# A graph layer's last edge pass: one-hots and places handed from VectorE and GpSimd to GpSimd and ScalarE

### What does this kernel compute?

```python
x = x + graph_attention(layernorm(x)) + linear_attention_block(layernorm(x))
x = x + experts(layernorm(x))

# graph_attention, N = 6250 nodes, 100000 edges sorted by dst, 8 heads of 32:
k_e = k[src] + e
v_e = v[src] + e
alpha = jnp.einsum('ehc,ehc->eh', q[dst], k_e) / jnp.sqrt(jnp.float32(OUT_CH))
...
p = jnp.exp(alpha - m[dst])
s = jax.ops.segment_sum(p, dst, num_segments=n)
w = p / (s[dst] + 1e-16)
out = jax.ops.segment_sum(v_e * w[:, :, None], dst, num_segments=n)
```

### Which lines change?

Before: GpSimd subtracts (`placed`), VectorE makes the one-hots of step 0. After: ScalarE computes `place - first node` itself, from the edge table with `jneg` as bias (Identity), six steps ahead, after the one-hot that last used the buffer is done; for that it loads six registers more in each turn, at step 2. GpSimd makes the one-hots of steps 0, 2 and 4 and subtracts nothing; it now waits for the matmul of step k - 6 and for the place. VectorE makes none. The one-hot of ScalarE belongs to the step of its copy (`LAGH = 0`), not to the one two steps back. The copy from the table takes 8 columns, not 9, of each tile. The last turn of ScalarE stands outside the loop. `jneg` is made anew before the pass without the row number that it holds in the pass before. The small table `pick`, used for the chunk ends of the softmax, lies in another region.

```diff
--- before.py
+++ after.py
@@ -62,10 +62,10 @@
 LAGP = 2
 LAGV = 6
 LAG = 2
-LAGH = 2
-BY_DVE = {0: 1}
+LAGH = 0
+LAGT = 2
 BY_ACT = {1: 1, 3: 2, 5: 3}
-BY_POOL = {2: 1, 4: 2}
+BY_POOL = {0: 1, 2: 2, 4: 3}
 KV = 128 + H // 2
 CUTS = (slice(0, 112), slice(112, T))
 WALK = STEPS + LAGQ + SU
@@ -164,7 +164,7 @@
         bo_e = sb("bo_e", [KB, D + 2])
         ends = sb("ends", [128, 8])
         fence = weights[0:H, 12014:12014 + 10 * CH].rearrange("p (k c) -> p k c", k=10)
-        pick = weights[:, 11400:11400 + H + CH + 128]
+        pick = region_r[:, ET * (RW + 2) + R_BO:ET * (RW + 2) + R_BO + H + CH + 128]
         of_head, of_chunk, to_rows = pick[:, 0:H], pick[:, H:H + CH], pick[0:H, H + CH:H + CH + 128]
         ends_c = weights[:, 11600:11600 + 4 * CH].rearrange("p (k c) -> p k c", k=4)
         back_c = weights[:, 11700:11700 + 2 * CH].rearrange("p (k c) -> p k c", k=2)
@@ -348,7 +348,7 @@
 
         meta_ready = sem("meta_ready")
         v_in = [sem(f"v_in{r}") for r in range(R)]
-        hot_dve, hot_act, hot_pool = sem("hot_dve"), sem("hot_act"), sem("hot_pool")
+        hot_act, hot_pool = sem("hot_act"), sem("hot_pool")
         place_ready, pv_ready, sum_done, acc_done = sem("place_ready"), sem("pv_ready"), sem("sum_done"), sem("acc_done")
 
         f_in = [sem(f"f_in{u}") for u in range(2)]
@@ -695,21 +695,16 @@
 
             def d_body(it):
                 for s in range(SU):
-                    if s in BY_DVE:
+                    if s not in BY_POOL:
                         continue
                     k = it * SU + s
-                    pool.wait_ge(meta_ready, k + 1)
+                    wait(pool, sum_done, k - SU + 1)
                     pool.sem_inc(gather_go, 1)
-                    placed = nc.gpsimd.tensor_tensor(place_in[:, s, :], pv[:, s, :, D + H], jb_all[:, bass.ds(k, 1)].broadcast_to((T, 2)),
-                                                     ALU.subtract)
-                    if s in BY_ACT:
-                        placed.then_inc(place_ready, 1)
-                    else:
-                        order(placed)
-                        for w in range(2):
-                            compared = nc.gpsimd.tensor_scalar(hot[:, s, w, :], iota[:, :], place_in[:, s, w:w + 1], None, ALU.is_equal)
-                        compared.then_inc(hot_pool, 1)
-                order.reset()
+                    pool.wait_ge(place_ready, k + 1)
+                    pool.sem_inc(gather_go, 1)
+                    for w in range(2):
+                        compared = nc.gpsimd.tensor_scalar(hot[:, s, w, :], iota[:, :], place_in[:, s, w:w + 1], None, ALU.is_equal)
+                    compared.then_inc(hot_pool, 1)
 
             def lower_weights(n):
 
@@ -957,10 +952,8 @@
             def sums(k, s, it):
                 if s in BY_ACT:
                     pe.wait_ge(hot_act, it * len(BY_ACT) + BY_ACT[s])
-                elif s in BY_POOL:
+                else:
                     pe.wait_ge(hot_pool, it * len(BY_POOL) + BY_POOL[s])
-                else:
-                    pe.wait_ge(hot_dve, it * len(BY_DVE) + BY_DVE[s])
                 pe.wait_ge(pv_ready, k + 1)
                 bank = psum[0:T, 4 + s % 3, 0:PV]
                 wait(pe, acc_done, k - 2)
@@ -1193,6 +1186,24 @@
                 copy(sc_a[:, bt * T:(bt + 1) * T], psum[:, bt % 4, 0:T]).then_inc(turned_out, 1)
             for g in late_at.values():
                 mix(NB - 1, g)
+            place_regs = [act.alloc_register(f"act_place{s}") for s in range(SU)]
+
+            def put_place(k, s):
+                at = act.snap(place_regs[s], min_val=0, max_val=ET - CH - 1)
+                fn(place_in[:, s, :], tile_pair(rec, at)[:, :, H], ACT.Identity, bias=jneg[:, bass.ds(k, 1)]).then_inc(place_ready, 1)
+
+            def used_place(it, s):
+
+                if s in BY_ACT:
+                    act.wait_ge(hot_act, it * len(BY_ACT) + BY_ACT[s])
+                else:
+                    act.wait_ge(hot_pool, it * len(BY_POOL) + BY_POOL[s])
+
+            act.wait_ge(rec_ready, 1)
+            act.wait_ge(m_outr, NB)
+            act.load(place_regs, walk[0:1, 2, LAGP:LAGP + SU])
+            for s in range(SU):
+                put_place(s, s)
             sview = rec[:, :, :].rearrange("p (b c) m -> p b c m", c=CH)
             for n, i in enumerate(PIECES):
                 act.wait_ge(shifted, n + 1)
@@ -1211,23 +1222,32 @@
 
             def act_hot(it, s):
 
-                act.wait_ge(place_ready, it * len(BY_ACT) + BY_ACT[s])
+                act.wait_ge(place_ready, it * SU + s + 1)
                 for w in range(2):
                     i = fn(hot[:, s, w, :], iota[:, :], ACT.Abs, bias=place_in[:, s, w:w + 1], scale=-1.0)
                 order(i)
                 fn(hot[:, s], hot[:, s], ACT.Relu, bias=1.0, scale=-1.0).then_inc(hot_act, 1)
 
-            def d_body(it):
+            def d_body(it, last=False):
                 act.load(regs, walk[0:1, 2, bass.ds(it * SU + LAGP, SU)])
                 for s in range(SU):
                     k, behind = it * SU + s, (s - LAGH) % SU
                     place = act.snap(regs[s], min_val=0, max_val=ET - CH - 1)
                     wait(act, sum_done, k - R + 1)
-                    copy(pv[:, s, :, D:D + H + 1], tile_pair(rec, place)[:, :, 0:H + 1]).then_inc(meta_ready, 1)
+                    copy(pv[:, s, :, D:D + H], tile_pair(rec, place)[:, :, 0:H]).then_inc(meta_ready, 1)
                     if behind in BY_ACT and s >= LAGH:
                         act_hot(it, behind)
                     elif behind in BY_ACT and not (isinstance(it, int) and it == 0):
                         act_hot(it - 1, behind)
+                    ahead = (s - LAGT) % SU
+                    if s >= LAGT and not last:
+                        if ahead == 0:
+                            act.load(place_regs, walk[0:1, 2, bass.ds(it * SU + SU + LAGP, SU)])
+                        used_place(it, ahead)
+                        put_place(k - LAGT + SU, ahead)
+                    elif s < LAGT and not (isinstance(it, int) and it == 0):
+                        used_place(it - 1, ahead)
+                        put_place(k - LAGT + SU, ahead)
                 order.reset()
 
             def upper_weights(n):
@@ -1245,8 +1265,9 @@
             for n in range(EARLY):
                 d_body(SPLIT - 1 + n)
                 upper_weights(n)
-            with act.Fori(SPLIT - 1 + EARLY, SI) as it:
+            with act.Fori(SPLIT - 1 + EARLY, SI - 1) as it:
                 d_body(it)
+            d_body(SI - 1, last=True)
             for s in range(SU - LAGH, SU):
                 if s in BY_ACT:
                     act_hot(SI - 1, s)
@@ -1650,6 +1671,7 @@
             dve.wait_ge(c_walk, 32)
             dve.wait_ge(turned, CT)
             by_place = rec[:, :, :].rearrange("p (b c) m -> p c b m", c=CH)
+            order(ts(jneg, jb_all, -1.0, None, ALU.mult))
             nc.vector.tensor_copy(by_place[:, :, :, H], dst_t[:, :].rearrange("p (c b) -> p c b", c=CH)).then_inc(rec_ready, 1)
             for g in late_at.values():
                 mix(NB - 1, (NB - 1) % 2, g)
@@ -1698,10 +1720,6 @@
                 for s in range(SU):
                     k = it * SU + s
                     dve.wait_ge(meta_ready, k + 1)
-                    if s in BY_DVE:
-                        wait(dve, sum_done, k - SU + 1)
-                        stt(hot[:, s], iota[:, :].unsqueeze(1).broadcast_to((T, 2, T)), jb_all[:, bass.ds(k, 1)],
-                            pv[:, s, :, D + H:D + H + 1].broadcast_to((T, 2, T)), ALU.add, ALU.is_equal).then_inc(hot_dve, 1)
                     dve.wait_ge(v_in[s], it * 16 + 16)
                     tt(pv[:, s, :, 0:D].rearrange("p w (h c) -> p w h c", h=H), vg[0:T, s].rearrange("p w (h c) -> p w h c", h=H),
                        pv[:, s, :, D:PV].unsqueeze(3).broadcast_to((T, 2, H, C)), ALU.mult).then_inc(pv_ready, 1)
```

### Where does the old version spend its time?

The page is one execution under the profiler, slowest core; times in us unless marked ns, Lnnn a source line. Parts: engine busy times, 40 slices in busy tenths (PEclk is TensorE's granted clock), DMA queues, the critical chain, the costliest instruction groups (busy, mean ns, idle before and its releaser), DMA issues.

```text
span 3413.1 us, 71878 instructions
## 1 busy us (share of the span) xinstructions
PE 3122.9 (91%) x17162; PEld 2440.0 (71%) x17162; DVE 2793.7 (82%) x5782; ACT 1691.1 (50%) x4461; POOL 1666.1 (49%) x1834
## 2 busy tenths in 40 slices
PE   4997999999999999999999488888889999999999
PEld 3776566666666666666666355555579999999999
DVE  6776798988889898898988989988977677776775
ACT  1222344434344344443443356655567777777776
POOL 2222777777777777777777278877720000000000
PEclk9999899999999999999999699999989999999999
DMA  7344999999999999999999377777710000000000
GB/s 180 116 120 144 237 265 270 268 263 266 254 265 265 266 262 265 266 266 262 264 268 255 110 229 224 226 229 227 227 39 16 12 18 12 12 18 12 17 13 9
DMA packets 521333, 592.15 MB, mean 173 GB/s; under 512 B 188090, under 2 KB 397273, under 8 KB 520997
## 3 DMA queue, kind: packets, MB, share of 16 engines
q1 hardware_dynamic: 310638, 347.54, 34.9%
q0 software_dynamic: 202016, 232.77, 26.1%
q10 hardware_dynamic: 8473, 9.56, 0.9%
HBM read 425.33 MB, written 163.37 MB: 172 GB/s over the span
## 4 chain that ended last, share of the span: by engine, by line
PE 49%; DMA 18%; DVE 14%; issue 7%; SPq 5%; POOL 3%; DVEq 3%; ACT 1%; ACTq 0%; POOLq 0%
PE psum L750 10%; PE psum L752 10%; PE psum L751 10%; PE psum L968 8%; DMA ve_d<-weights 7%; DMA weights<-kv_tab,idx 6%; DVE weights L1515 3%; PE psum L812 3%; PE psum L828 3%; POOL weights L660 2%; DMA region_r<-kv_tab,idx 2%; DVEq L1709 2%; DVE part L1529 2%; DVE region_s L1706 1%; DVE kv_more L1515 1%
## 5 line engine op out<-in xcount | busy, mean ns | idle before, releaser
L660 POOL DMA_INDIRECT weights<-kv_tab,idx x450 | 550.3, 1223 | 243.7 <-issue 145.6
L828 PE MATMUL psum<-region_x,weights 125*125 x1800 | 487.0, 393 | 72.3 <-DVE kv_more L1523 23.1
L968 PE MATMUL psum<-region_s 125*125 125x264 f32 x1800 | 451.9, 400 | 71.8 <-DVE region_s L1706 69.5
L1272 ACT ACTIVATE region_s<-psum,bns 128x250 f32<-128x250 f32 x800 | 402.7, 554 | 229.8 <-PE psum L752 229.8
L812 PE MATMUL psum<-we,weights 64*125 64x256 f32 x1800 | 512.9, 405 | 0.0
L1142 ACT ACTIVATE weights<-psum,region_s 125x250 f32<-125x250 f32 x450 | 211.2, 469 | 521.8 <-PE psum L820 519.9
L1759 DVE TENSOR_TENSOR parts_h<-region_s,parts_h 128x500 fp32r<-128x500 f32 x400 | 270.5, 681 | 241.4 <-ACT parts_h L1276 207.3
L968 PEld LDWEIGHTS psum<-region_s 125*125 125x125 f32 x1800 | 303.8, 187 | 219.8 <-DVE region_x L1695 64.6
L828 PEld LDWEIGHTS psum<-region_x,weights 125*125 125x125 f32 x1800 | 320.9, 189 | 175.2 <-issue 136.1
L812 PEld LDWEIGHTS psum<-we,weights 64*125 64x125 f32 x1800 | 298.9, 185 | 182.3 <-issue 152.8
L660 POOL DMA_INDIRECT kv_more<-kv_tab,idx x300 | 369.2, 1231 | 100.0 <-issue 81.2
(11 more groups left out here) (260 smaller groups left out, 7575.7 us busy)
## 6 DMA issues: line engine op xcount, KB each, us to landing
region_s<-ve_d SPq DMA_DIRECT2D x450, 256.0 KB, 3.1
ve_d<-weights SPq DMA_DIRECT2D x225, 256.0 KB
ve_d<-kv_more SPq DMA_DIRECT2D x150, 256.0 KB, 6.5
weights<-in_attr_t SPq DMA_DIRECT2D x450, 62.5 KB
ve_d<-region_r SPq DMA_DIRECT2D x75, 256.0 KB
kv_tab<-region_s SPq DMA_DIRECT2D x50, 224.0 KB
region_s<-ab_d SPq DMA_DIRECT2D x450, 1.0 KB
weights<-kv_tab,idx POOLq DMA_INDIRECT x450
```

What stands on the lines that cost most here:

```text
L660: nc.gpsimd.indirect_dma_start(kg[r][0:T, w, :], None, kv_tab, bass.IndirectOffsetOnAxis(idx[:, r, w:w + 1], 0)).then_inc(gathered[r], 16)
L828: last = mm(psum[0:T, 2 + s % 2, w * D:(w + 1) * D], hott[:, s % RA, w * T:(w + 1) * T], q_all[:, bass.ds(j, 1), :].rearrange("p o d -> p ...
L968: last = mm(bank, hot[:, s, w, :], pv[:, s, w, 0:PV], start=(w == 0), stop=(w == 1))
L1272: last = fn(fh[:, layer, o, :], psum[:, bk + e % 2, o * BN:(o + 1) * BN], ACT.Relu, bias=bns[:, layer, 1, col:col + 1], scale=bns[:, layer ...
```

### What were the times without the change?

| | us |
|---|---|
| median of 3 runs | 3412.91 |
| lowest and highest | 3409.88, 3422.22 |
| the profiled execution, its own time | 3415.2 |
| its span in the profile | 3413.1 |
| first and last multiply of the last edge pass (L1706) start at | 1969.1, 2488.0 |
| busy in the whole span: PE, DVE, ACT, POOL | 3122.9, 2793.7, 1691.1, 1666.1 |

### What was expected?

VectorE was taken to bound the last edge pass, 6.92 us a turn. With ScalarE and VectorE each near 6.5 us, a mean turn of 6.6 to 6.65 saved 22 us over 75 turns: 3391 us, range 3376 to 3411.

### Faster or slower?

Run time went up by 1.8%.

The changed kernel took 3472.96 us (median; 3470.17 to 3476.58), the kernel before 3411.46 us in the same comparison: a ratio of 1.018, 95% interval 1.0168 to 1.0193. It is slower by 61.5 us. The prediction had 3391 us.

The account below looks back on a forecast made before the run.

Parts of the forecast that it names:

- ScalarE's turn: Last edge pass: 4.1 us busy, with six place operations and a second load, 7.2 us without overlap, about 6.5 with it.
- a second load of 0.97 us: Last edge pass: ScalarE loads registers once more in each turn, at the 0.97 us it already stands at its load.
- six small operations that mostly overlap: Last edge pass: ScalarE's six place operations each turn, at most 0.2 us each, can mostly overlap.
- The prediction's way to the other side: Last edge pass: ScalarE's second load and one-hot waits don't overlap; turn 7.25 us, 25 us longer, 3438 us; slower 0.09.
- Its other half: Last edge pass: ScalarE's waits on the one-hots two steps back don't overlap, within the 7.25 us turn; slower 0.09.
- VectorE's one-hot: Last edge pass: without it VectorE's next multiply starts 0.41 us sooner, at most 31 us over 75 turns.
- VectorE sets the turn: Last edge pass: VectorE sets the turn's length, busy 274.69 of 305 us; TensorE only follows, idle 66.8 us.
- within 0.5%: Whole kernel: the outcome that its time changes by no more than 0.5%, given a chance of 0.31.
- VectorE's load stayed: Last edge pass: VectorE stands 0.98 us behind the first multiply loading registers, and nothing of that goes away.
- GpSimd had room for six one-hot halves: Last edge pass: six halves at 948 ns take 5.7 us of GpSimd's turn, with waits some 6.2.
- the places of the first turn cost nothing: Before the last edge pass: the pre-made places fall into ScalarE's idle time.
- a full GpSimd: Turns that also split expert weights: GpSimd, already busy 65.34 of 70 us, becomes the limit; about 5 us of gain go.

### Why was the prediction wrong?

**The main cause.** ScalarE became the engine that sets the pass. The change gave it six place operations and a second register load in each turn, and its turn grew to 7.8 us, where the rest needed 6.93 us before. With this work taken off ScalarE again (the places of the first turn reused in all others) and the rest of the change kept, the kernel took 3403.5 us, 0.34% less than the kernel before (3413.8 us beside it), where the changed kernel took 3473.0 us, 1.8% more. With this work alone, and VectorE keeping its one-hot, it took 3491.0 us, 2.2% more.

**The step that failed: ScalarE's turn was put at about 6.5 us.** The prediction took 4.1 us of busy time, a load of 0.97 us, a second load of 0.97 us and six small operations that mostly overlap, some 0.5 us in all. Two terms were too small.

- The loads. 0.97 us was read from the idle time of one kind ("issue") in front of ScalarE's copies in the kernel before. That idle time is only what the profile could not name: it stood in 32 of the turns, and in others the gap at the load was put on TensorE, 1.59 us in one of them. The load has a row of its own on ScalarE's sequencer, in the kernel before too:

```profile
L1221 ACTq TENSOR_LOAD <-region_s x75: 747/1325/1585, 1966.8 to 2478.1; - x75
```

  The row's median hides that half of the loads last some 0.76 us and half some 1.34, 1.05 us on average. In the changed kernel the two loads last 2.10 us a turn, and the two gaps at them are 2.51 us, not 1.94: behind a load ScalarE also needs about 0.2 us to start its next instruction (a load ended at 2312.68, the copy behind it started at 2312.89). With one load of ten registers in place of the two of six (1.60 us on average), the turn was 0.52 us shorter, and the kernel lost 26.4 us and not 61.5, so some 35 us of the loss hang on this.
- The small operations. They hardly overlap. ScalarE starts the next instruction 0.18 to 0.21 us after a place operation, so six take about 1.1 us, and its busy time rose from 4.1 to 5.15 us a turn, where the forecast had left some 0.5 us for them. The operation itself takes 0.28 to 0.30 us, not the 0.2 us of a plain copy. The Trainium skill, in "ScalarE: Activation LUTs", section "Rules for kernel authors", budgets some 0.3 us for each ACTIVATE with its bias as a pointer operand; the 283 ns median of this trace agrees.

5.15 us busy and 2.51 us in the two gaps make 7.66 of the 7.80 us. ScalarE waits for next to nothing else: the matmul that its copy needs had ended 3 to 5 us before.

**The rival that came true.** The prediction's way to the other side, a second load that does not overlap, was the right mechanism. Its size, a turn of 7.25 us and 3438 us, was too small by the gaps at the loads (1.94 us for 2.51); its 1.2 us for the six operations covered the 1.05 measured. Its chance of 0.09 was low: 6.5 us for ScalarE stood against 6.5 us for VectorE, so there was no slack at all behind the forecast, and an error of a tenth on that term was enough to turn the sign. Its other half, waits for GpSimd's one-hots, had no part: with two steps more between the one-hot and the overwriting of its place the kernel took 3469.3 us.

**The gain was put too high as well.** VectorE's one-hot was priced at 0.41 us a turn, 31 us. In the kernel before with that one-hot left out, the time fell by 0.34% (0.2 to 0.49%), some 12 us, and the turn by 0.15 us. That VectorE sets the turn was right, and its busy time did fall, by 0.38 us a turn. But its idle time at its own register load rose from 0.62 to 0.85 us: part of the load had run behind the one-hot, and without it the next add started 1.93 us after the multiply and not 1.66. The multiply's mean rose as well, from 697 to 710 ns. Even on a free ScalarE the change was worth 0.34%, as the changed kernel without ScalarE's new work shows, inside "within 0.5%".

**What held.** VectorE's load stayed, GpSimd had room for six one-hot halves (5.0 us busy a turn when the pass runs at 6.8 us; 5.7 was forecast), and the places of the first turn cost nothing. In the eight turns that also split expert weights the prediction let some 5 us go to a full GpSimd. Without ScalarE's new work these turns took 61.0 us, 3 us more than before, but GpSimd was busy only 38.20 of 45.20 us in six of them, so it was not full; why they are longer was not looked into.

**The lower clock costs nothing that shows.** In the changed kernel TensorE's granted clock falls in places. Two stretches, with window, us, busy us of TensorE (instructions), its weight loads, VectorE, ScalarE, GpSimd, then the clock:

```profile
2300.70:2309.30 8.60, 8.58 (x24) 6.41 (x24) 5.91 (x12) 5.91 (x24) 3.89 (x6) 0.65 0.57 158
2309.60:2315.60 6.00, 5.96 (x24) 4.01 (x24) 4.76 (x11) 3.55 (x15) 4.46 (x6) 1.00 0.73 229
```

  The same 24 matmuls take 8.58 us at a mean of 0.65, most of it at the lower level of 1.2 GHz, and 5.96 us at 2.4 GHz. Just before the first stretch TensorE had been busy only 2.11 of 4.70 us. The Trainium skill, "TensorE: Matmul & The Clock Gate", section "Part 1: The HAM clock gate", has these two levels and puts the fall down to an idle TensorE; the trace agrees for this stretch, though the same idle times before the start at 2083.61 us were followed by a clock of 1.00. The lower clock is a result of ScalarE's lateness, since it is back at 1.00 in the run without ScalarE's new work. It does not lengthen the turns. Two turns at a time, from one start of TensorE to the one two turns on:

```profile
2051.66:2067.64 15.98, 14.44 (x48) 10.36 (x49) 12.13 (x25) 10.29 (x43) 8.21 (x12) 0.81 0.63 190
2067.64:2083.61 15.97, 12.27 (x48) 8.05 (x49) 11.97 (x25) 10.29 (x43) 8.82 (x12) 1.00 0.66 204
```

  TensorE is busy 2.2 us longer in the first pair, and the pair takes the same time. Later in the pass a pair at 0.81 took 16.02 us and the next one, at 1.00, 15.20, which together is again twice the 15.6 us of the pairs around them.

**What stays open.** The split between the six operations and the second load was not measured apart: when only the operations were left out, the trace showed no second load either. Nor is it shown why the register load has two lengths.

### What carries over to other kernels?

Before work goes to an engine "with room", add up its whole turn: the busy time, every register load at its sequencer's own duration (the mean, not the median, where it has two lengths) with the start of the next instruction behind it, and each small operation at the distance from its start to the next start, not at nothing. If that sum comes out at the pass's length, the move is a bet with nothing behind it. And leave the work out first, without giving it to anyone: that one run (0.34% here) shows about what any re-distribution of it can bring, while its busy time alone, 0.41 us a turn, promised more than twice that.

### What did the runs show of the hardware?

- A load of six registers from on-chip memory has two lengths on ScalarE, some 0.76 us (the shortest 0.743) in 37 of 75 turns and some 1.34 in 38, alternating; on VectorE some 0.82 and 1.40. The length goes with the words that are read, not with the place in the loop: in the changed kernel the six words that took the long load at the start of a turn also took it at step 2 of the turn before. ScalarE's next instruction starts about 0.2 us after the load. Ten registers took some 1.0 or 2.2 us, 1.60 on average against 1.05, so one longer load is cheaper than two. The Trainium skill, "DMA: Bandwidth & Descriptors", section "Latency and other measured facts", gives a floor of about 600 ns for such a load; the shortest here, 743 ns, lies above it.
- A releaser that the profile names in front of an instruction behind a register load can be a bystander. On ScalarE 28.9 us "for GpSimd" stayed when GpSimd had two steps more of time, and only 0.5 us stayed when the second load was joined to the first. On VectorE an add stood 1.14 us "for TensorE" behind a load, while the sum it took had been ready 1.92 us before it started.
- GpSimd's one-hot half takes 948 ns on average in the old pass, 846 ns with three one-hots a turn and none on VectorE in a turn of 6.8 us, and 757 ns in the changed kernel. Why was not looked into.
